# Mamba block with adaptive norm on 8 cores: chunk 1's Silu at the 29th decay, three pairs of exponent banks, two products of ones

### What is the reference?

```python
mod = (silu(c) @ wmod).reshape(2, 6, 1, 128)
sa, ca, ga, sb, cb, gb = (mod[:, k] for k in range(6))
ga, gb = (sign(g) * max(|g|, 0.25) for g in (ga, gb))
h = layernorm(x) * (1 + ca) + sa              # x: 2 x 2048 x 128
xi, z = split(h @ W_in.T, 2)                  # 256 wide each
u = silu(causal_conv4(xi) + conv_b)
B, C = split(u @ W_x.T, 2)                    # 16 states each
dt = softplus(u @ W_dt.T + b_dt)
s_t = exp(dt_t * A) * s_{t-1} + dt_t * B_t * u_t      # state 256 x 16
y_t = sum_n(s_t * C_t)
x = x + ga * (((y + D * u) * silu(z)) @ W_out.T)
h = layernorm(x) * (1 + cb) + sb
x = x + gb * (gelu(h @ bin(w1).T + b1) @ bin(w2).T + b2)   # bin(w) = mean|w| * sign(w)
```

### What does the change do?

`last_silu` moves from the third step to the 29th decay. B and C, the softplus and the suffix sums of chunk 1 and its projections on TensorE come at earlier steps; the span of the prior state and the product `old` come later. From the 7th step on the exponents rotate over three pairs of banks, the third being `ab_ps`, and all four loads go to `bank_y`, so each waits for all products of the load ahead. `step_group` becomes `step_mm`, one step at a time. Two products of ones into a free bank stand between the first load and chunk 1's B and C.

```diff
@@ -46,7 +46,8 @@
 HALF_STEPS = STEPS // HALF
 LOADS = HALF * 2
 LOAD_STEPS = STEPS // LOADS
-LOAD_AT = (None, 3, 6, 10)
+EARLY = 6
+LAST_SILU_AT = 28
 E_RING = 3
 S_RING = 14
 DVE_PRODUCTS = (29, 31)
@@ -183,8 +184,7 @@
         y_banks = (bank_y, bank_c)
         xt_banks = (bank_b, da_ps[:, 1, :], bank_b, bank_y)
         x_banks = ((bank_a, bank_b), (bank_b, bank_a), (bank_a, bank_b), (bank_y, bank_c))
-        step_banks = (da_ps[:, 0:2, :], da_ps[:, 2:4, :])
-        load_banks = (bank_y, bank_b, bank_y, bank_b)
+        step_banks = (da_ps[:, 0:2, :], da_ps[:, 2:4, :], ab_ps[:])
         spread_banks = (da_ps[:, 2, :], da_ps[:, 3, :])
         da_banks = [da_ps[:, k, :] for k in range(DA_BANKS)]
 
@@ -259,7 +259,11 @@
 
         def step_slot(q):
 
-            return (q + 1) % 2
+            return (q + 1) % 2 if q < EARLY else (1, 0, 2)[(q - EARLY) % 3]
+
+        def step_before(q):
+
+            return max((p for p in range(q) if step_slot(p) == step_slot(q)), default=None)
 
         def step_parts(q):
 
@@ -433,7 +437,7 @@
                 half, n = divmod(i, NSTATE)
                 if n == 0:
                     pool.wait_ge(S["dtu_done"], made(OWN, half))
-                if i == NSTATE:
+                if i == NSTATE + 8:
                     pool.wait_ge(S["span_done"], 1)
                     pool.tensor_tensor(old[:], span[:], part[:], ALU.mult).then_inc(S["old_done"], 1)
                 pool.wait_ge(own_b_full[n // PER_BLOCK], 16)
@@ -538,6 +542,12 @@
                 act.wait_ge(S["dtu_done"], made(OWN, half))
                 act.activation(dt_own[:, half, :], dt_banks[OWN][half], ACT.Copy).then_inc(S["own_dt"], 1)
 
+            def last_silu():
+
+                act.preload_act_table_set(SILU_TABLE)
+                silu_x(1)
+                act.preload_act_table_set(EXP_LN_TABLE)
+
             def beside_first(i):
 
                 if i == 2:
@@ -549,6 +559,8 @@
                     silu_x(2)
                     silu_x(OWN)
                     act.preload_act_table_set(EXP_LN_TABLE)
+                if i == LAST_SILU_AT:
+                    last_silu()
                 if i in KEEP_AT:
                     keep_own_dt(KEEP_AT.index(i))
                 for c in (OWN, 2):
@@ -558,12 +570,6 @@
                         soft_exp(c, SOFT_AT[c].index(i))
                         soft_log(c, SOFT_AT[c].index(i), 1)
 
-            def last_silu():
-
-                act.preload_act_table_set(SILU_TABLE)
-                silu_x(1)
-                act.preload_act_table_set(EXP_LN_TABLE)
-
             def silu_gate():
 
                 act.preload_act_table_set(SILU_TABLE)
@@ -582,16 +588,14 @@
 
             def beside_steps(q):
 
+                if q == 0:
+                    bc_copy(1)
+                if q in (1, 4):
+                    soft_exp(1, q // 4)
+                    soft_log(1, q // 4, 1)
                 if q == 2:
-                    last_silu()
-                if q == 3:
-                    bc_copy(1)
-                if q in (4, 6):
-                    soft_exp(1, (q - 4) // 2)
-                    soft_log(1, (q - 4) // 2, 1)
-                if q == 4:
                     copy_b()
-                if q == 8:
+                if q == 12:
                     prior_span()
                 if q == HALF_STEPS + 4:
                     copy_sums(0)
@@ -787,7 +791,7 @@
                 if g >= 2:
                     dve.wait_ge(S["o_sums"], g - 1)
                 pair = slice(blk * P + pr * 2 * STRIP, blk * P + (pr + 1) * 2 * STRIP)
-                d = load_banks[q // LOAD_STEPS][:, pair].rearrange("p (j d) -> p j d", j=2)
+                d = bank_y[:, pair].rearrange("p (j d) -> p j d", j=2)
                 dve.tensor_tensor(x_places[g % 2][:, 2 * pr:2 * pr + 2, :].rearrange("p j (n d) -> p j n d", n=NSTATE),
                                   e_places[q % E_RING].rearrange("p j (n d) -> p j n d", n=NSTATE),
                                   d.unsqueeze(2).to_broadcast([P, 2, NSTATE, STRIP]), ALU.mult).then_inc(S["x_done"], 1)
@@ -896,10 +900,10 @@
 
             def beside_steps(q):
 
-                if q in (4, 8):
-                    front_dt(1, (q - 4) // 4)
-                    front_dtu(1, (q - 4) // 4)
-                    suffix_sums(1, (q - 4) // 4)
+                if q in (2, 5):
+                    front_dt(1, q // 4)
+                    front_dtu(1, q // 4)
+                    suffix_sums(1, q // 4)
                 if q == HALF_STEPS + 4:
                     carry_states(0)
 
@@ -1083,35 +1087,35 @@
                 half, c, _ = GROUPS[k * LOAD_STEPS // HALF]
                 if k == 0:
                     pe.wait_ge(S["suffix_part"], HALF)
-                elif k == 1:
-                    pe.wait_ge(S["suffix_done"], HALF + 1)
                 else:
-                    pe.wait_ge(S["x_done"], (k - 1) * LOAD_STEPS)
+                    pe.wait_ge(S["x_done"], k * LOAD_STEPS)
                 for t in range(TT):
-                    last = pe.transpose(load_banks[k][:, t * P:(t + 1) * P], dtu[c][:, half, t * P:(t + 1) * P], ident[:])
+                    last = pe.transpose(bank_y[:, t * P:(t + 1) * P], dtu[c][:, half, t * P:(t + 1) * P], ident[:])
                 last.then_inc(S["d_load"], 1)
 
-            def step_group(g):
-
+            def step_mm(q):
+
+                g = q // HALF
                 half, c, blk = GROUPS[g]
-                if g == 0:
+                if q == 0:
                     pe.wait_ge(S["diag_a_r"], 1)
                     pe.wait_ge(S["suffix_part"], HALF)
                 if (c, blk) == (1, 0):
                     pe.wait_ge(S["suffix_done"], HALF + half + 1)
                 first = 1 + (c - 1) * CH + blk * P
-                for q in (HALF * g, HALF * g + 1):
-                    if q < 2:
-                        pe.wait_ge(S["part_done"], (TILES - DA_BANKS, TILES)[q])
-                    else:
-                        pe.wait_ge(S["e_done"], q - 1)
-                    for k in range(2):
-                        j = 2 * (q % HALF) + k
-                        rows = slice(j * STRIP, (j + 1) * STRIP)
-                        last = pe.matmul(step_banks[step_slot(q)][:, k, :], dt_pair[rows, half, first:first + P],
-                                         diag_a[rows, half * NSTATE:(half + 1) * NSTATE, :].rearrange("p n d -> p (n d)"),
-                                         start=True, stop=True)
-                    last.then_inc(S["step_mm"], 1)
+                if q < 2:
+                    pe.wait_ge(S["part_done"], (TILES - DA_BANKS, TILES)[q])
+                elif step_before(q) is not None:
+                    pe.wait_ge(S["e_done"], step_before(q) + 1)
+                else:
+                    pe.wait_ge(S["suffix_done"], HALF * 2)
+                for k in range(2):
+                    j = 2 * (q % HALF) + k
+                    rows = slice(j * STRIP, (j + 1) * STRIP)
+                    last = pe.matmul(step_banks[step_slot(q)][:, k, :], dt_pair[rows, half, first:first + P],
+                                     diag_a[rows, half * NSTATE:(half + 1) * NSTATE, :].rearrange("p n d -> p (n d)"),
+                                     start=True, stop=True)
+                last.then_inc(S["step_mm"], 1)
 
             def sum_group(g):
 
@@ -1162,6 +1166,12 @@
 
                 for _ in range(n):
                     pe.matmul(da_ps[:, 0, :].rearrange("p (a m) -> p a m", m=P), ones[:],
+                              ones[:].unsqueeze(1).to_broadcast([P, CH // P, P]), start=True, stop=True)
+
+            def keep_busy(n):
+
+                for _ in range(n):
+                    pe.matmul(bank_c.rearrange("p (a m) -> p a m", m=P), ones[:],
                               ones[:].unsqueeze(1).to_broadcast([P, CH // P, P]), start=True, stop=True)
 
             def warm_rows(n):
@@ -1214,19 +1224,22 @@
                 proj_dt(c, 1)
             in_x(1)
             load_d(0)
-            for g in range(len(GROUPS)):
-                if g == 2:
-                    proj_bc(1)
-                    proj_dt(1, 0)
-                    turn_b()
-                step_group(g)
+            keep_busy(2)
+            proj_bc(1)
+            step_mm(0)
+            proj_dt(1, 0)
+            step_mm(1)
+            turn_b()
+            for g in range(1, len(GROUPS)):
+                for q in (HALF * g, HALF * g + 1):
+                    step_mm(q)
                 if g >= 2:
                     sum_group(g - 2)
                     if g - 2 == HALF_GROUPS - 1:
                         turn_sums(0)
-                if g in LOAD_AT:
-                    load_d(LOAD_AT.index(g))
-                if g == 2:
+                if HALF * g % LOAD_STEPS == 0:
+                    load_d(HALF * g // LOAD_STEPS)
+                if g == 1:
                     proj_dt(1, 1)
             for g in (len(GROUPS) - 2, len(GROUPS) - 1):
                 sum_group(g)
```

### What did one profiled run look like?

The page is one execution under the profiler, slowest core; times in us unless marked ns, Lnnn a source line. Parts: engine busy times, 40 slices in busy tenths (PEclk is TensorE's granted clock), DMA queues, the critical chain, the costliest instruction groups (busy, mean ns, idle before and its releaser), DMA issues.

```text
span 199.8 us, 2230 instructions; the slowest of 8 cores (183.3 to 199.8 us)
## 1 busy us (share of the span) xinstructions
PE 182.8 (91%) x674; PEld 75.1 (38%) x674; DVE 142.7 (71%) x251; ACT 115.1 (58%) x164; POOL 129.4 (65%) x136
## 2 busy tenths in 40 slices
PE   7888999998999869995899799978999999998994
PEld 2232344443334313331232232215444634543694
DVE  1698599832999962658467866799992999994600
ACT  2514256837999469661736546778748466440470
POOL 3198937896999689991999900006982799981000
PEclk9996788888888865688568888885588888899999
DMA  4893069940299800000999400000000000000001
GB/s 82 227 225 111 13 74 307 281 182 3 40 223 251 337 2 3 0 0 0 203 295 162 183 0 0 0 3 0 0 0 2 2 2 0 0 0 3 0 0 52
DMA packets 8868, 16.33 MB, mean 82 GB/s; under 512 B 1268, under 2 KB 5112, under 8 KB 8856
## 3 DMA queue, kind: packets, MB, share of 16 engines
q1 hardware_dynamic: 8856, 16.19, 31.3%
HBM read 15.79 MB, written 0.39 MB: 81 GB/s over the span
## 4 chain that ended last, share of the span: by engine, by line
PE 46%; ACT 4%; issue 1%; DVE 0%; ACTq 0%
PE stage_ps L1150 16%; PE da_ps L1111 10%; PE stage_ps L1127 6%; PE ab_ps L1157 2%; PE da_ps L1307 1%; PE stage_ps L1148 1%; ACT da_ps L522 1%; PE stage_ps L1136 1%; ACT xn L510 1%; PE ab_ps L1314 1%; PE stage_ps L1314 1%; PE ab_ps L1031 1%; PE ab_ps L1258 1%; ACT dt_first L528 1%; PE ab_ps L1246 1%
## 5 line engine op out<-in xcount | busy, mean ns | idle before, releaser
L440 POOL TENSOR_TENSOR own_d<-dtu,own_d 128x512 f32<-128x512 f32 x32 | 39.4, 1269 | 2.7 <-DVE part L778 2.7
L428 POOL TENSOR_TENSOR own_d<-dtu,brep 128x512 f32<-128x512 f32 x28 | 34.6, 1272 | 6.7 <-DMA brep<-bc_scratch 5.0
L1111 PE MATMUL da_ps<-diag_a,dt_pair 32*128 32x512 f32 x128 | 30.0, 824 | 5.9 <-ACT h_all L510 3.2
L510 ACT ACTIVATE xn<-da_ps 128x1024 f32<-128x1024 f32 x22 | 21.9, 1021 | 11.8 <-PE da_ps L1111 11.8
L451 POOL TENSOR_TENSOR xn<-xn,brep 128x512 f32<-128x512 f32 x10 | 12.4, 1266 | 23.6 <-DVE xn L820 23.6
L522 ACT ACTIVATE da_ps<-log_odd,cols 128x512 f32<-128x512 f32 x32 | 21.5, 686 | 10.7 <-DVE xn L820 4.4
L502 ACT ACTIVATE da_ps<-dt_first,cols 128x512 f32<-128x512 f32 x32 | 20.9, 681 | 9.4 <-DVE part L778 5.5
L778 DVE CUSTOM_DVE_ANT_0 da_ps<-da_ps,own_d 128x512 f32<-128x512 f32 x30 | 20.2, 708 | 7.7 <-ACT da_ps L502 7.0
L1026 PE MATMUL ab_ps<-h_all,wconv 128*128 128x512 f32 x40 | 21.0, 680 | 0.0
L1111 PEld LDWEIGHTS da_ps<-diag_a,dt_pair 32*128 32x128 f32 x128 | 9.6, 231 | 21.0 <-ACT h_all L510 8.4
L1150 PE MATMUL stage_ps<-xn,ident 128*128 128x512 f32 x24 | 13.0, 675 | 0.0
(11 more groups left out here) (233 smaller groups left out, 319.0 us busy)
## 6 DMA issues: line engine op xcount, KB each, us to landing
brep<-bc_scratch SPq DMA_DIRECT2D x15, 512.0 KB, 11.7
own_d<-bc_scratch SPq DMA_DIRECT2D x8, 512.0 KB, 11.7
front_a<-in_x SPq DMA_DIRECT2D x2, 256.0 KB, 5.5
front_a<-in_convw_t SPq DMA_DIRECT2D x1, 512.0 KB, 6.2
x_late<-in_x SPq DMA_DIRECT2D x2, 256.0 KB, 7.8
w<-in_w_t SPq DMA_DIRECT2D x2, 256.0 KB
brep<-bc_scratch SPq DMA_DIRECT2D x2, 256.0 KB, 6.7
win<-in_win_t SPq DMA_DIRECT2D x1, 256.0 KB, 4.3
```

Of the source, the lines that this page charges most:

```text
L428: pool.tensor_tensor(drive[:, i % RING, :], dtu[0][:, half, :], brep[:, n, :], ALU.mult).then_inc(S["drive_pool"], 1)
L440: pool.tensor_tensor(own_d[:, i, :], dtu[OWN][:, half, :], own_d[:, NSTATE + n, :], ALU.mult).then_inc(S["own_drive"], 1)
L510: act.activation(e_places[q % E_RING], step_banks[step_slot(q)], ACT.Exp).then_inc(S["e_done"], 1)
L1111: last = pe.matmul(step_banks[step_slot(q)][:, k, :], dt_pair[rows, half, first:first + P], diag_a[rows, half * NSTATE:(half + 1) * NSTATE ...
```

### How long did it take before?

| | |
|---|---|
| time, median of 3 runs | 201.41 us (201.03 to 202.01) |
| profiled execution: its own time, its span | 201.62 us, 199.8 us |
| spans of the 8 cores | 183.3 to 199.8 us |
| mean granted TensorE clock of the profiled core | 0.807 of full speed |
| TensorE busy | 182.8 us (91%) |
| VectorE busy | 142.7 us (71%) |
| GpSimd busy | 129.4 us (65%) |
| ScalarE busy | 115.1 us (58%) |
| chain of waits: sums of the own scan (L1150) | 16% of the span |
| chain of waits: exponent products (L1111) | 10% of the span |

### Did it help?

Faster: a run takes 4.2% less time than it did.

The changed kernel took 192.84 us (median of 4 runs, 192.18 to 193.92) against 201.71 us before (201.03 to 202.47): a ratio of 0.958 with a 95% interval of 0.953 to 0.964, or 8.9 us less.

The account below looks back on a forecast made before the run. Taken as bound: the steps' chain of TensorE, ScalarE and VectorE, then TensorE, if the own scans keep ahead. Terms 1.7 + 4.35 + 3.2 + 0.5 - 2.5 = 7.2 us less, giving 194.4 us, range 191.5 to 198.8.

Parts of the forecast that it names:

- VectorE's 3.69 us at the Silu goes, the last reduction ends 2.0 us later, net 1.7 us: Between second and third step: Silu's table loads leave the stage, ending VectorE's 3.69 us wait; last reduction 2.0 later; 1.7 gained.
- ScalarE's wait of 4.35 us for the suffix sum goes: At the 9th step: moving the span to the 13th, with sums three steps earlier, removes ScalarE's wait for chunk 1's second; 4.35 us.
- The two wide gaps between groups close, 3.2 us: Three groups starting 4.8 and 3.8 us apart close to TensorE's own pace of 2.7 us; 3.2 us gained.
- The third pair is worth 0.5 us: Over the later groups: a third pair of banks takes the remaining short waits for exponents; about 0.5 us gained.
- 2.5 us are given back: Cost of the products of ones, TensorE's suffix-sum wait before the third pair, and loads waiting in one bank: about 2.5 us.
- Behind the steps the end moves by what the last step moves: After the steps TensorE is busy 40.00 of 40.00 us, so the kernel's end shifts by as much as the last step.

### Why was the prediction right, and which terms were off?

The direction and the size held: 7.2 us less were forecast (194.4 us, range 191.5 to 198.8), 8.9 us were measured (192.84 us). The main cause of the outcome is that the stage of the 32 steps, from the first load to the first sum of the own scan, became 10.5 us shorter on the profiled core (74.5 to 64.0 us), most of it because the steps no longer stop for chunk 1's Silu, projections and suffix sums. Built up one part at a time, by the median span of cores with a granted clock under 0.87: moving the span of the prior state to the 13th step gave 2.6 us (198.0 to 195.4), moving chunk 1's Silu and everything behind it ahead 3.8 us more (to 191.6), and the third pair with its single load bank and the ones 2.3 us more (to 189.3). The first two together are 6.4 of 8.7 us. The kernel before itself took 198.9 us on such cores of one chip and 197.8 us on the other, so each part is known to about 1 us. That the sum came so close is in part luck: the forecast had 4.35, 4.9 and -2.0 us for these three parts, too much for the first two by about 3 us together and too little for the last by about 4.

- "VectorE's 3.69 us at the Silu goes, the last reduction ends 2.0 us later, net 1.7 us": both parts came about: the wait went, and from first load to last reduction it took 3.6 us before and 5.7 us after, 2.1 us more. But the wait ahead of the second product grew from 1.35 to 2.26 us, as the projections now stand ahead of it. With the 3.2 us of the gaps between groups below, the forecast gave the early Silu 4.9 us; by the medians it was worth 3.8 us.
- "ScalarE's wait of 4.35 us for the suffix sum goes": it went, but most of the measurements give it less. With the later span alone the kernel took 198.2 us, 3.6 us less than the kernel before on the same chip; cores under 0.87 gained 2.6 us (3.4 us on that chip alone). VectorE still made that sum on the way to its next product, and in the kernel before TensorE stood only 3.24 us at that place. The cores over 0.87 gained 5.5 us, with a clock that rose too, from 0.93 to 0.95.
- "The two wide gaps between groups close, 3.2 us": they closed, from 4.8 and 3.8 us to 2.5. Part of it goes with the clock, which no step of the prediction named: between 68 and 82 us TensorE was granted 0.58 with gaps and 0.81 without. How much of the gain that makes was not separated. A measure of it is one execution of the changed kernel without the ones: one core was granted 0.65 in that stretch and took 62.0 us for the stage, while the others, at 0.89 to 1.00, took 57.6 to 60.1 us. Among the cores over 0.87 the gain is 12.5 us (187.1 to 174.6) rather than 8.7, and their median clock rose from 0.93 to 0.98.
- "The third pair is worth 0.5 us": mis-sized, the step that failed. Taken back alone from the changed kernel it cost 4.0 us on cores under 0.87 and 3.5 us on the others, 2.9 us of it in the stage. The prediction took the group's time as fixed at 2.7 us; at a granted clock of 1.00 groups are 3.0 and 2.3 us apart in turn with two pairs, 2.2 us with three.
- "2.5 us are given back", for the ones, the loads in one bank and the first wait for the third pair: near. The loads in one bank cost about 1.9 us: with two pairs and two load banks, without the ones, the stage took 58.6 us at its shortest, with two pairs, one load bank and the ones 60.6 us, and the ones make 0.1 us of that. The ones, taken out of the changed kernel, gave nothing: 192.8 and 193.4 us with cores near 0.83. The first use of the third pair waited 0.75 us on the profiled core.
- "Behind the steps the end moves by what the last step moves": it did not quite. On the profiled core the tail grew by 3.8 us, while its granted clock stayed 0.81 where it had returned to 1.00 at 175 us before; the head, all that stands ahead of the first load, shrank by 2.7 us, while the clock fell later. On cores over 0.87 the tail kept its length (55.4 to 55.8 us before, 55.2 to 56.0 us after). What sets the times of that fall and return was not tried, nor whether any part of the change bears on them.

The Silu's share alone can't be had by putting it back: with the Silu late, the ones left out and everything else as changed, the stage was as long as before (68.3 us at its shortest), and 3.7 us longer than with the later span alone, since the third pair is the place of chunk 1's dt and its first use then waited 5.31 us. Early Silu and third pair depend on each other.

### What carries over to other kernels?

Where steps rotate over pairs of banks, look at whether the distance between groups alternates. Here it did with two pairs (3.0, then 2.3 us) and not with three (2.2 us), and the third pair was worth 2.9 us of the stage, though with two pairs TensorE was shown as busy for 8.88 of 9.00 us between 86 and 95 us: waits inside a group of products do not show as idle time. When a bank is taken from another use to get that pair, count both sides. Compare times at the same granted clock: here one clock or the other moves a core by 11 to 16 us, more than the 8.9 us of the change.
